# Slot feed-forward in pairs of slots, on 64-column tiles of TensorE, with the second weights on ScalarE's DMA queue

### What does this kernel compute?

```python
xn = _rms_norm(x, norm_weight, RMS_EPS)
tok = _l2_normalize(xn)
sl = _l2_normalize(slots) * scale[:, None]
logits = jnp.einsum('sd,btd->bst', sl, tok)
dispatch_w = jax.nn.softmax(logits, axis=-1)
combine_w = jax.nn.softmax(logits, axis=-2)
y = jnp.einsum('btd,bst->bsd', xn, dispatch_w)
y = jnp.einsum('sio,bsi->bso', fc1_weight, y) + fc1_bias
y = jax.nn.gelu(y, approximate=False)
y = jnp.einsum('sio,bsi->bso', fc2_weight, y) + fc2_bias
out = jnp.einsum('bsd,bst->btd', y, combine_w)
```

### What was edited?

The loop takes two slots at a time. The first products of the two slots write rows 0 to 63 and rows 64 to 127 of the same accumulators, each from a stationary operand of 64 columns, and their matmuls alternate; the GELU, the transposes and the copies then work on 128 rows, and the second products alternate in the same way. The stationary operand of the first product is read straight from `yT`, without GpSimd's copy. Five pairs of each weight are held in place of four single slots; SyncE loads the first weights and stores the outputs, ScalarE issues the loads of the second weights. The outputs are read back in five chunks, four of them while the loop still runs. The dispatch uses contractions of 32 rows on four row groups, writing four accumulators; the mixing uses stationary operands of 32 columns on four column groups, all eight tiles' bias products first. In the setup the constants of the stage are loaded during the stage before, the sums of squares move to ScalarE, and several steps run in halves. The diff, cut to its core:

```diff
+            for dst, name in ((kept.slots[:, :], "ffn_slots"), (kept.scale[:, :], "ffn_scale"), (kept.b2[0:SLOTS, :], "ffn_b2"), (kept.b2[SLOTS:P, :], "ffn_b2")):
+                sp.dma_start(dst, a[name]).then_inc(kept.ffn_in, 16)
+            sp.dma_start(kept.gain[:, :], a["ffn_norm_w"].partition_broadcast(P)).then_inc(kept.ffn_in, 16)
...
-WR = 4
+NPAIR = SLOTS // 2
+PAIRS_IN = 5
+Y_BUFS = 3
+HTILES = HT
+CHUNKS = (8, 16, 24, 29, NPAIR)
...
-        w1 = [sb(f"ffn_w1_{i}", [HD2 + 1, 2, F]) for i in range(WR)]
-        w2 = [sb(f"ffn_w2_{i}", [P, FC, D]) for i in range(WR)]
-        slots = sb("ffn_slots", [SLOTS, D])
-        scale = sb("ffn_scale", [SLOTS, 1])
-        b2 = sb("ffn_b2", [SLOTS, D])
-        gain = sb("ffn_norm_w", [P, D])
+        w1 = [sb(f"ffn_w1_{i}", [HD2 + 1, 2, 2, F]) for i in range(PAIRS_IN)]
+        w2 = [sb(f"ffn_w2_{i}", [P, 2, FC, D]) for i in range(PAIRS_IN)]
+        y2s = sb("ffn_y2s", [P, HIMG, D])
...
+        g = [sb(f"ffn_g{i}", [P, F]) for i in range(2)]
+        gT = [sb(f"ffn_gT{i}", [P, FC, P]) for i in range(2)]
+        y2 = [sb(f"ffn_y2_{i}", [P, D]) for i in range(Y_BUFS)]
...
+        mid = bank("ffn_mid", (P, 1024))
         low = [bank(f"ffn_low{i}") for i in range(2)]
-        w1_in = [sem(f"ffn_w1_in{i}") for i in range(WR)]
-        w2_in = [sem(f"ffn_w2_in{i}") for i in range(WR)]
-        small_in = sem("ffn_small_in")
-        y_out = [sem(f"ffn_y_out{i}") for i in range(WR)]
-        y_in = [sem(f"ffn_y_in{i}") for i in range(2)]
+        rounds = ((mid[:, 0:512], mid[:, 512:1024], low[0][:, :], low[1][:, :]),
+                  (big[0][:, 0:512], big[0][:, 512:1024], big[1][:, 0:512], big[1][:, 512:1024]))
+        outs = (mid[:, 0:512], mid[:, 512:1024], big[1][:, 0:512], big[1][:, 512:1024],
+                big[0][:, 0:512], big[0][:, 512:1024], low[0][:, :], low[1][:, :])
...
+        def y_parts(q, r, m):
+            src = rounds[q % 2][r][0:HD2, :].rearrange("p (m t a s) -> p m t a s", m=2, t=2, a=2)[:, m]
+            out = yT[0:HD2, m, :, :].rearrange("p s (a b r) -> p b a s r", a=2, r=4)[:, 2 * q:2 * q + 2, :, :, r]
+            return out, src
...
-            for c in range(WR):
-                load(0, c)
-            with sp.Fori(0, LOOPS) as i:
-                for c in range(WR):
-                    load(i + 1, c)
-                    store(i, c)
-            for c in range(WR):
-                store(LOOPS, c)
-            for c in range(WR):
-                sp.wait_ge(y_out[c], (LOOPS + 2) * 16)
-            for k in range(2):
-                sp.dma_start(y2s[:, k * HIMG:(k + 1) * HIMG, :], y_dram[:, k * HIMG:(k + 1) * HIMG, :]).then_inc(y_in[k], 16)
...
+            def load_w1(p):
+                c = p % PAIRS_IN
+                need(sp, fc1_done, p - PAIRS_IN + 1)
+                src = a["ffn_w1"][2 * p:2 * p + 2, :, :].rearrange("s (p k) f -> p s (k f)", k=2)
+                sp.dma_start(w1[c][0:HD2, :, :, :].rearrange("p s k f -> p s (k f)"), src).then_inc(w1_in[c], 16)
+                sp.dma_start(w1[c][HD2:HD2 + 1, :, 0, :], a["ffn_b1"][2 * p:2 * p + 2, :].unsqueeze(0)).then_inc(w1_in[c], 16)
+
+            def store(p):
+                sp.wait_ge(y2_ready, p + 1)
+                sp.dma_start(y_dram[2 * p:2 * p + 2, :, :].rearrange("s b d -> (s b) d"), y2[p % Y_BUFS][:, :]).then_inc(y_out[p % Y_BUFS], 16)
+
+            def collect(lo, hi):
+                for c in range(Y_BUFS):
+                    sp.wait_ge(y_out[c], 16 * len(range(c, hi, Y_BUFS)))
+                for par in range(2):
+                    rows = slice(par * SLOTS + 2 * lo, par * SLOTS + 2 * hi)
+                    sp.dma_start(y2s[rows, :, :], y_dram[2 * lo:2 * hi, par * HIMG:(par + 1) * HIMG, :]).then_inc(y_in, 16)
+
+            for p in range(PAIRS_IN):
+                load_w1(p)
+            for p in range(NPAIR + 2):
+                if p + PAIRS_IN < NPAIR:
+                    load_w1(p + PAIRS_IN)
+                if p >= 2:
+                    store(p - 2)
+                    for lo, hi in zip((0,) + CHUNKS, CHUNKS):
+                        if p == min(hi + 3, NPAIR + 1):
+                            collect(lo, hi)
...
+            def load_w2(p):
+                c = p % PAIRS_IN
+                need(act, fc2_done, p - PAIRS_IN + 1)
+                src = a["ffn_w2"][2 * p:2 * p + 2, :, :].rearrange("s (p c) d -> p s (c d)", c=FC)
+                act.dma_start(w2[c][:, :, :, :].rearrange("p s c d -> p s (c d)"), src).then_inc(w2_in[c], 16)
+
+            for p in range(PAIRS_IN):
+                load_w2(p)
...
+            for q in range(4):
+                act.wait_ge(y_full, q + 1)
+                for r in range(2):
+                    for m in range(2):
+                        nc.scalar.copy(*y_parts(q, r, m)).then_inc(yT_act, 1)
+            for p in range(NPAIR):
+                j = p % 2
+                act.wait_ge(fc1_done, p + 1)
+                need(act, t_done, 2 * (p - 1))
+                nc.scalar.activation(g[j][:, :], big[j][:, 0:F], ACT.Gelu).then_inc(gelu_done, 1)
+                if p >= 3 and p + 2 < NPAIR:
+                    load_w2(p + 2)
...
+            for q in range(4):
+                for m in range(2):
+                    for t in range(2):
+                        for r in range(4):
+                            rows = slice(r * 32, (r + 1) * 32)
+                            at = (2 * m + t) * P
+                            mm = nc.tensor.matmul(rounds[q % 2][r][0:HD2, at:at + P], xn[rows, 2 * q + t, m:D:2],
+                                                  disp2[rows, 2 * q + t, :, :].rearrange("p a s -> p (a s)"), start=True, stop=True)
+                mm.then_inc(y_full, 1)
...
+            def fc1(p):
+                j, c = p % 2, p % PAIRS_IN
+                need(pe, gelu_done, p - 1)
+                pe.wait_ge(w1_in[c], 32 * (p // PAIRS_IN + 1))
+                for lo, hi in ((0, 512), (512, F)):
+                    for k, rows in ((0, HD2 + 1), (1, HD2)):
+                        for s in range(2):
+                            mm = nc.tensor.matmul(big[j][s * IMG:(s + 1) * IMG, lo:hi], yT[0:rows, k, 2 * p + s, :], w1[c][0:rows, s, k, lo:hi],
+                                                  start=(k == 0), stop=(k == 1))
+                mm.then_inc(fc1_done, 1)
+
+            def turn(p):
+                j = p % 2
+                pe.wait_ge(gelu_done, p + 1)
+                for k in range(FC):
+                    if k % 3 == 0:
+                        need(pe, gT_ready, 2 * (p - 1) + k // 3 + 1)
+                    at = k // 3 * 512 + k % 3 * P
+                    mm = nc.tensor.transpose(mid[:, at:at + P], g[j][:, k:F:FC], kept.ident[:, :])
+                    if k % 3 == 2:
+                        mm.then_inc(t_done, 1)
+
+            def fc2(p):
+                j, c = p % 2, p % PAIRS_IN
+                need(pe, y2_ready, p - 1)
+                pe.wait_ge(w2_in[c], 16 * (p // PAIRS_IN + 1))
+                for k in range(FC):
+                    if k % 3 == 0:
+                        pe.wait_ge(gT_ready, 2 * p + k // 3 + 1)
+                    for s in range(2):
+                        at = slice(s * IMG, (s + 1) * IMG)
+                        mm = nc.tensor.matmul(low[j][at, 0:D], gT[j][:, k, at], w2[c][:, s, k, :], start=(k == 0), stop=(k == FC - 1))
+                mm.then_inc(fc2_done, 1)
+
+            for p in range(NPAIR + 2):
+                if p < NPAIR:
+                    fc1(p)
+                if 1 <= p <= NPAIR:
+                    turn(p - 1)
+                if p >= 2:
+                    fc2(p - 2)
...
+            pe.wait_ge(comb2_ready, 2)
             for t in range(NT):
-                mm = nc.tensor.transpose(low[0][:, t * SLOTS:(t + 1) * SLOTS], flat[:, t * P:(t + 1) * P], kept.ident[0:SLOTS, 0:SLOTS])
-            mm.then_inc(pe_pre, 1)
-            pe.wait_ge(dve_pre, 9)
+                mm = nc.tensor.transpose(big[0][:, t * P:(t + 1) * P], comb2[:, t, :, :].rearrange("p a s -> p (a s)"), kept.ident[:, :])
+            mm.then_inc(bd_full, 1)
+            pe.wait_ge(bd_ready, 1)
+            pe.wait_ge(y2_ready, NPAIR)
+
+            def combined(t, src, first):
...
+                for b in range(4):
+                    n = 4 * t + b
+                    at = slice(b * 32, (b + 1) * 32)
+                    mm = nc.tensor.matmul(outs[t][at, 0:D], comb_bd[:, n * 32:(n + 1) * 32], src(n), start=first, stop=not first)
+                return mm
...
-                nc.tensor.matmul(low[t % 2][:, 0:D], combT[:, t * P:(t + 1) * P], b2[:, :], start=True, stop=False)
-                for b in range(TPI):
-                    mm = nc.tensor.matmul(low[t % 2][:, 0:D], comb_bd[t % 2][:, b, :], y2s[:, t * TPI + b, :], start=False, stop=(b == TPI - 1))
...
+                combined(t, lambda n: kept.b2[:, :], True)
+            pe.wait_ge(y_in, 32 * len(CHUNKS))
             for t in range(NT):
...
```

(194 more changed lines are left out.)

205 lines of the change are left out of this document (21 added, 184 removed).

### What did one profiled run look like?

How to read it: one execution, slowest core, us unless ns; L and a number is a source line. 1 busy time by engine, 2 the same in 40 slices (tenths; PEclk the granted TensorE clock), 3 DMA queues, 4 the chain that set the end, 5 groups by cost and what they waited for, 6 DMA issues and landing times. The chain is left out here.

```text
span 2585.1 us, 36975 instructions
## 1 busy us (share of the span) xinstructions
PE 2133.9 (83%) x13796; PEld 1346.3 (52%) x13796; DVE 1547.8 (60%) x2763; ACT 871.8 (34%) x1342; POOL 605.0 (23%) x520
## 2 busy tenths in 40 slices
PE   5866767675648999998758999999999999995596
PEld 5732222222224666667436666666666566663375
DVE  3757989989943111111137777877777777874332
ACT  3023535353403111110014545545454545451011
POOL 0005444445420000000011322323132322323101
PEclk9967878887868999995779999999999999997698
DMA  6010000000032777762130101110011101100584
GB/s 173 1 27 0 1 0 0 0 0 0 1 77 71 222 216 222 216 197 51 39 75 2 38 2 38 38 38 25 14 38 38 38 2 38 38 2 15 158 254 139
DMA packets 56954, 164.49 MB, mean 64 GB/s; under 512 B 13431, under 2 KB 30059, under 8 KB 56075
## 3 DMA queue, kind: packets, MB, share of 16 engines
q1 hardware_dynamic: 56042, 160.97, 22.3%
q0 software_dynamic: 768, 1.57, 0.2%
HBM read 153.27 MB, written 9.24 MB: 63 GB/s over the span
## 5 line engine op out<-in xcount | busy, mean ns | idle before, releaser
L1702 PE MATMUL enc_g<-s_enc_h1T,s_enc_w 96*128 96x512 f32 x576 | 262.4, 606 | 15.6 <-ACT s_enc_h1T L1532 15.6
L511 POOL TENSOR_TENSOR s_mam_dbu<-s_mam_dtu,s_mam_b 128x1536 f32<-128x1536 f32 x64 | 221.3, 3461 | 190.3 <-ACT s_mam_b L559 110.0
L812 DVE TENSOR_TENSOR_SCAN s_mam_state<-mam_da,s_mam_dbu 128x512 f32<-128x512 f32 x192 | 220.6, 1204 | 46.5 <-ACT mam_da L599 23.7
L1489 POOL TENSOR_TENSOR s_enc_var<-s_enc_var,s_enc_neg_half 128x2 f32<-128x2 f32 x96 | 67.1, 699 | 743.8 <-DVE s_enc_var L1826 743.8
L701 PE MATMUL mam_y<-s_mam_hc,s_kept_ident 128*128 128x512 f32 x384 | 222.3, 726 | 0.7 <-DVE s_mam_hc L818 0.7
L599 ACT ACTIVATE mam_da<-s_mam_dt,s_mam_decay 128x480 f32<-128x480 f32 x192 | 124.0, 660 | 251.1 <-DVE s_mam_state L812 244.4
L1712 PE MATMUL enc_g<-s_enc_w,s_enc_gT 128*128 128x192 f32 x1152 | 199.6, 330 | 0.9 <-ACT s_enc_gT L1570 0.9
L1778 DVE TENSOR_SCALAR s_enc_kbd<-s_enc_kT,s_kept_head_rows 96x512 f32<-96x512 f32 x192 | 187.2, 1042 | 18.6 <-ACT s_enc_kT L1540 18.6
L1638 PE MATMUL enc_g<-s_enc_hT,s_enc_w_qkv 96*96 96x512 f32 x384 | 172.7, 603 | 20.4 <-ACT s_enc_hT L1532 14.4
L1712 PEld LDWEIGHTS enc_g<-s_enc_w,s_enc_gT 128*128 128x128 f32 x1152 | 185.9, 190 | 6.0 <-issue 1.7
L1702 PEld LDWEIGHTS enc_g<-s_enc_h1T,s_enc_w 96*128 96x128 f32 x576 | 106.8, 192 | 146.5 <-issue 146.5
(11 more groups left out here) (310 smaller groups left out, 3880.7 us busy)
## 6 DMA issues: line engine op xcount, KB each, us to landing
s_ffn_w<-ffn_w SPq DMA_DIRECT2D x128, 576.0 KB, 3.9
s_enc_w<-enc_w SPq DMA_DIRECT2D x24, 576.0 KB, 8.4
s_moe_wi<-moe_wi SPq DMA_DIRECT2D x23, 576.0 KB, 5.5
s_moe_wo<-moe_wo SPq DMA_DIRECT2D x23, 576.0 KB, 5.4
s_tok_x<-x_grid SPq DMA_DIRECT2D x6, 1296.0 KB, 12.7
s_enc_rows<-enc_rows SPq DMA_DIRECT2D x12, 576.0 KB, 6.7
s_enc_w_qkv<-enc_w_qkv SPq DMA_DIRECT2D x12, 432.0 KB, 3.6
ffn_y_scratch<-s_ffn_y SPq DMA_DIRECT2D x64, 48.0 KB, 3.5
```

The costliest lines, as they stand in the source:

```text
L511: nc.gpsimd.tensor_tensor(dbu[s % 2][:, :, :], dtu[n % 2][:, :, :], b_sb[s % 2][:, :].unsqueeze(1).broadcast_to([P, CI, HTOK]), ALU.mult). ...
L812: nc.vector.tensor_tensor_scan(state[s % 2][:, c, :], da_bank[q % 2][:, :], dbu[s % 2][:, c, :], 0.0, ALU.mult, ALU.add).then_inc(scanned, 1)
L1702: mm = nc.tensor.matmul(ring.bank(use)[:, :], w_1[f // 2 % 2][:, j, m * P:(m + 1) * P], h1T[:, j, :], start=(j == 0), stop=(j == 1))
```

### How long did it take before?

| what | value |
|---|---|
| time, median of 3 runs | 2585.2 us (2584.1 to 2591.39) |
| the profiled execution's own time | 2587.61 us |
| its span in the profile | 2585.1 us |
| TensorE matmul busy, of the whole span | 2133.9 us (83%) |
| VectorE busy | 1547.8 us (60%) |
| ScalarE busy | 871.8 us (34%) |
| read from and written to memory | 153.27 MB, 9.24 MB |
| mean granted TensorE clock | 0.891 of full |

### Did it help?

The kernel now needs 4.9% less time.

The kernel after took 2458.4 us (median of 4 runs, 2452.2 to 2467.4), the kernel before 2585.2 us: a ratio of 0.951 (95% interval 0.947 to 0.954), 126.8 us faster. The profiled execution of after was its longest, 2467.4 us with a span of 2465.6 us, so differences of spans come out a few us smaller than those of medians: 119.5 us here.

The account below looks back on a forecast made before the run. The prediction took the weight loads to bound the loop once TensorE needed about 6 us a pair: 5 + 309 + 35 = 349 us for the stage, 149 less, so 2436 us, between 2400 and 2495.

Parts of the forecast that it names:

- TensorE would no longer be the limit, at about 6 us a pair: Slot loop: overlapping column halves cut products from 9.1 to 4.5 us and transposes to 1.3; weights then set the pace.
- the alternative without overlap: Slot loop: column halves run one after the other, 10.4 us a pair, gain some 75 us, kernel 2510 us.
- The DMA would run at 265 GB/s thanks to two queues: Weight stream in the loop: 265 GB/s taken, with two queues and whole-pair loads; first loads before had mean near 237.
- The stream would last 309 us from 5 us into the stage: Feed-forward stage: 75.5 MB of weights and 6.3 MB of outputs written and read back take 309 us, starting about 5 us in.
- Most of the read-back is hidden: End of the stage: most of the outputs' read-back is hidden, part of the 35 us allowed after the last weights.
- 35 us after the last weights: End of the stage: last products, last read-back, mixing and norms together take 35 us.
- the forecast quarter to half of 42.6: Mixing: its 42.6 us of matmuls, at a granted clock of 0.55, become a quarter to a half of that.
- The setup would take 45 to 50 us and hide behind the stream: Stage setup: shrinks from 74 to 45 to 50 us, hidden behind the weight stream as five pairs are asked for at once.
- The slower case: Loop: halves serial, TensorE at half clock in a third of it, 440 us; mixing unshortened; kernel about 2625 us; slower 0.02.

### Why was the prediction right, and where it missed?

**Main cause.** The kernel took 2458.4 us, 126.8 less than before, where 2436 were forecast. Before, TensorE set the pace of the loop over slots: 11.3 us for two slots, busy throughout. After, TensorE needs 5.7 us for them, and the loads of the weights set the pace, 9.4 us. That the loads are the new limit is shown by the run that left half of the second weights in memory from the sixth pair on, 15.9 MB, and no compute: it took 2401.1 us, 57 less than after.

**TensorE would no longer be the limit, at about 6 us a pair: held.** A pair takes TensorE 5.7 us where it waits for nothing. The overlap of the two column halves carries this: with both slots multiplied on the same half the loop was TensorE's again, 324 us at 0.99 of the clock with the DMA engines at 0.80, and the kernel took 2486.8 us. So of the 127 us gained the overlap is worth 28, as the loads allow no more. The other 98 are there without it in the loop. By the traces they are a setup of 41 us in place of 62, a mixing of 30 in place of 65, in which the products take 5.8 us on four column groups and took 42.6, and transposes of two slots in the time of one, 1.05 us a pair in place of 2.0, some 30 us in all. These are lengths read from the traces; no run took one of them back alone. The forecast had the alternative without overlap at 10.4 us a pair and 2510 us; it is 10.1 and 2487. The Trainium skill says that matmuls on different tiles of the array can run concurrently (TensorE: Matmul & The Clock Gate, Part 3: Packing small matmuls); this trace agrees for two halves in 32-bit float, 4.12 us for the second layer on one half and 2.17 on two.

**The alternation of the slots within a pair: not a condition.** With the slots taken one after the other, but on their own halves, the kernel took 2463.9 us, 6 more.

**The DMA would run at 265 GB/s thanks to two queues: the rate nearly, the reason not.** With all loads on one queue the kernel took 2452.8 us, the same within the intervals. From 800 to 873 us, before any output was read back, the stream moved 260 GB/s in the kernel after and 271 with one queue. The forecast had also read from the loop before, 209 GB/s at a DMA share of 0.70, that full engines would move 299; at a share of 0.99 they moved 268.

**The stream would last 309 us from 5 us into the stage: the step that failed.** Counted from 738 us, as the forecast does, the first load was issued 7 us in, and the last first product began 329.6 us later, 20.6 us more than forecast. Together with the 7 us at the end, told below, that is 30 us; the forecast is off by only 22 because the profiled execution is 9 us longer than the median. The forecast put the read-back of the outputs into the sum as bytes, at the rate of the weights. Its chunks are 16 neighbouring partitions wide, and while one lands, the whole stream slows: 144 GB/s for 7 us, both queues together, after 275 before it. With the same bytes read back once, on 64 partitions, after the loop, the kernel took 2439.3 us, 19 less than after and 13 less than with one queue and the same chunks; 9 us are the bytes alone. The slowing is thus worth 4 to 10 us. The rest of the longer stream is a stop of 4 us at the start of the loop and a lower rate of this one execution (260 GB/s before any chunk, where the run with one read-back had 272), for which no run shows a cause. By the Trainium skill (SBUF — State Buffer, Door 1: The DMA port swizzle) partitions 0 to 15 reach 4 of the 16 ports, and a transfer of 1 MiB onto them alone was measured at 104 GB/s. The 144 GB/s here, with another queue at work beside it, point the same way; that it is the ports and not the long rows of 24.5 KB was not tried apart.

That the run with one read-back comes within 3 us of the forecast 2436 is partly luck: its last first product began 301 us after the first load, 8 less than forecast, and 44.5 us followed in place of 35.

**"Most of the read-back is hidden", and 35 us after the last weights: too little by 7.** It took 42.3 us, although the mixing's products took 5.8 us and not the forecast quarter to half of 42.6. The last chunk kept the mixing waiting for 10.9 us; read back in one piece the whole took 17.7 us, against 16.9 for the last two chunks, of 10 and 6 partitions.

**The setup would take 45 to 50 us and hide behind the stream: held, but only just.** From 738 us it took 48. Five pairs held stop the stream for 4 us. With three, the kernel took 2475.1 us, 17 more.

**The slower case**, halves that do not overlap and a clock at half: TensorE's granted clock did fall, to 0.82 in the loop, but behind waits for weights, where it had time to spare. In the run that took the slots in turn it was 0.97, and that run was not faster. The case was also added up wrong: a loop of 440 us, a setup of 50 and a mixing of 70 are 62 us more than the stage's 498, so about 2647 us and not 2625.

### What carries over to other kernels?

Before pricing a faster engine, price the next limit: here TensorE's time for a pair was cut from 11.3 us to 5.7 and the loads let 9.4 through. With a stream at its limit, whatever shares it is paid in full: look in the trace at what the stream moves while a small transfer onto few partitions lands, and check that hiding it is worth more than it costs the stream. Buffers buy a head start, and here they were worth the time for which the stream would otherwise stand still before the first use: some 17 us more of standing still, 17 us more in all. And before one execution's stages are set against a forecast, see where that execution lies among the others: here it was 9 us above the median.

### What did the runs show of the hardware that was not expected?

- A transfer onto 16 partitions slows transfers of another queue too: 904 to 911 us in after, 1.01 MB at 144 GB/s with the DMA engines busy, against 275 GB/s in the 15 us before. With all loads on one queue the dip is there too: 108 GB/s from 890 to 895 us and 100 from 965 to 970, each behind 5 us at 313 and 330.
- A second queue did not raise the rate of large loads: 270 GB/s on one queue, 268 on two, in the first 41 us of the stage.
- Matmuls of two column halves overlap at each change of half, alternating or not: two slots took TensorE 10.1 us on one half, 8.2 in turn on two, 5.7 alternating.
- A store of 96 KB landed 29.1 us (median) after its issue behind loads on the same queue, and 1.7 us where the queue was empty.
